# Joining two attention stages of a decoder block into one program block, with the passage between them split by token tile

## What was changed

Both attention stages stand in one block, so no engine waits for all others between them. What was a single passage is now done tile by tile: the second stage's order holds the residual add, the statistics, the norm, the high and low halves, and the projection of the queries, each for one tile of 128 tokens, and `cross_orders` places its other work around them. The PSUM banks of the last output projections and of the context projections are laid out anew, and the last output projection of tile 0 and tile 1 comes before the last context projection. The query weights' high and low halves are formed in the first stage. The rebuilt w1 and the first raw part of the next weights are loaded before the first stage ends; the last part's store comes after the stacking of the queries. The clearing of semaphores by GpSimd is done beside the second stage. The reciprocal of the running sums is replaced by Ln and Exp(-x) on ScalarE and one Newton step in two VectorE operations, with one table set for Ln and Exp loaded by hand. The rebuilding operations are spread otherwise: 37 up to the end of the first unit (34 before), 95 in the three further units (83 before) and 18 in the tail by `TAIL_OPS` (21 before, with the remaining 12 of the 150 between the context's values and the last residual add). SBUF tiles are moved so that those of both stages can be alive together.

```diff
+        def out_bank(l, t):
+
+            return pj[:, 0 if l < LAST else t, :] if l >= LAST - 1 else po[:, t, :]
+
+        def context_bank(i):
+            return mid[:, i - 1, :] if i > 1 else pj[:, 1, :]
+
+        s.close()
+        feed = Feed(of_feed)
+        rebuilding = Rebuilding(nc, nf4, wt, nf4_step, part_in, inv_done, deq_in)
+        left = Left(context, feed, rebuilding)
...
+            def load_first_raw():
+
+                first, c0 = ATT_PARTS // PARTS, PART * (ATT_PARTS % PARTS)
+                sp.dma_start(feed.raws[:, first, c0:c0 + PART], a["w"][first, :, c0:c0 + PART]).then_inc(across.first_in, 16)
+
+            def load_first_weight():
+                for k in range(PARTS):
+                    sp.dma_start(feed.raws[:, 0, PART * k:PART * (k + 1)], nf4_out[k]).then_inc(across.w1_in, 16)
...
@@ -434,11 +523,14 @@
             parts(3)
             load_context()
             parts(4)
+            sp.wait_ge(o_ready, TILES * UNITS)
+            load_first_raw()
+            sp.wait_ge(nf4_stored, 16 * PARTS)
+            load_first_weight()
             stack_keys()
-            parts(*range(5, ATT_PARTS))
-            sp.wait_ge(nf4_stored, 16 * ATT_PARTS)
-            sp.wait_ge(k_stacked, 16 * 8)
-            sp.wait_ge(values_in, 16 * 4)
+            parts(*range(5, ATT_PARTS - 1))
+            sp.wait_ge(squared, 8 * UNITS)
+            left.parts, left.k_stacked, left.nf4_stored, left.y_ready = parts, k_stacked, nf4_stored, y_ready
...
+            def inverse_guess(n):
+
+                act.wait_ge(cum_ready, n + 1)
+                after(act, prob_enz, n - 1)
+                nc.scalar.activation(enz[:, n % 2], ps[:, 0, :].rearrange("p (t m) -> p t m", t=4), ACT.Ln).then_inc(logs_done, 1)
+                act.wait_ge(logs_done, n + 1)
+                nc.scalar.activation(enz[:, n % 2], enz[:, n % 2], ACT.Exp, scale=-1.0).then_inc(guessed, 1)
...
             def unit(n):
                 m, l = n - 1, n - 2
                 if l >= 0:
                     take_out(l)
                 act.wait_ge(clipped, n + 1)
+                if n == 0:
+                    nc.scalar.preload_act_table_set("natural_log_exp_and_others")
                 nc.scalar.activation(es[:, n % 2], es[:, n % 2], ACT.Exp).then_inc(es_done, 1)
                 if m >= 0:
                     turned_ok(m)
@@ -511,12 +613,15 @@
                     turned_qv(m)
                 if n:
                     values(n, 0)
+                inverse_guess(n)
+                if n:
                     squares(m)
                     values(n, 1)
...
+            nc.scalar.preload_act_table(ACT.Silu)
...
             turned_qv(LAST)
+            high_keys(0)
+            act.wait_ge(values_in, 16 * 4)
+            nc.scalar.activation(region.wq_h[:], context.wq[:], ACT.Copy).then_inc(across.wq_hi, 1)
             squares(LAST)
-            high_keys(0)
+            take_out(LAST)
             high_keys(1)
-            take_out(LAST)
...
+            pool.wait_ge(across.wq_hi, 1)
+            G.tensor_tensor(region.wq_l[:], context.wq[:], region.wq_h[:].bitcast(F32), ALU.subtract).then_inc(across.wq_lo, 1)
...
             def inverse_sums(n):
-                dve.wait_ge(cum_ready, n + 1)
-                after(dve, prob_enz, n - 1)
-                V.reciprocal(enz[:, n % 2], ps[:, 0, :].rearrange("p (t m) -> p t m", t=4)).then_inc(enz_done, 1)
+
+                dve.wait_ge(guessed, n + 1)
+                total = ps[:, 0, :].rearrange("p (t m) -> p t m", t=4)
+                V.scalar_tensor_tensor(total, total, -1.0, enz[:, n % 2], ALU.mult, ALU.mult).then_inc(corrected, 1)
+                dve.wait_ge(corrected, n + 1)
+                V.scalar_tensor_tensor(enz[:, n % 2], total, 2.0, enz[:, n % 2], ALU.add, ALU.mult).then_inc(enz_done, 1)
...
@@ -819,13 +917,15 @@
                 rotate(0, 3)
                 rebuild(1)
                 rope_add(0, 1)
-                rebuild(6)
+                rebuild(1)
                 a_evac(0, 0)
                 a_evac(0, 1)
-                inverse_sums(0)
+                rebuild(2)
                 a_evac(0, 2)
                 a_evac(0, 3)
-                rebuild(4)
+                rebuild(2)
+                inverse_sums(0)
+                rebuild(8)
...
 
             def unit(n):
                 m, l = n - 1, n - 2
@@ -853,7 +953,9 @@
                 rebuild(2)
                 w2_evac(m, 2)
                 w2_evac(m, 3)
+                rebuild(3)
                 inverse_sums(n)
+                rebuild(1)
                 mean_squares(m)
                 a_evac(n, 0)
...
@@ -883,37 +985,29 @@
             for n in range(1, UNITS):
                 unit(n)
             ok_chain(LAST)
-            rebuild(3)
+            rebuild(TAIL_OPS[0])
             ok_sum(LAST)
             ok_eps(LAST)
             add_out(LAST - 1, 0)
-            rebuild(3)
+            rebuild(TAIL_OPS[1])
+            take_context(0)
+            for i in range(4):
+                w2_evac(LAST, i)
+            low_keys(0)
+            rebuild(TAIL_OPS[2])
+            last_squares(0)
+            rebuild(TAIL_OPS[3])
+            last_squares(1)
+            gated(LAST, (0,))
+            gated(LAST, (1,))
             add_out(LAST - 1, 1)
-            rebuild(2)
-            w2_evac(LAST, 0)
-            w2_evac(LAST, 1)
-            rebuild(1)
-            w2_evac(LAST, 2)
-            w2_evac(LAST, 3)
-            rebuild(5)
-            last_squares(0)
-            rebuild(2)
-            take_context(0)
-            gated(LAST, (0,))
-            last_squares(1)
             take_context(1)
-            rebuild(1)
-            gated(LAST, (1,))
+            rebuild(TAIL_OPS[4])
+            low_keys(1)
             take_context(2)
-            low_keys(0)
-            low_keys(1)
-            take_context(3)
-            rebuild(4)
             values_of_context(0)
-            values_of_context(1)
-            rebuild(NF4_OPS * ATT_PARTS)
-            add_out(LAST, 0)
-            add_out(LAST, 1)
+            rebuild(TAIL_OPS[5])
+            left.add_out, left.take_context, left.values_of_context, left.added = add_out, take_context, values_of_context, added
...
@@ -1088,35 +1182,45 @@
                         last = nc.tensor.transpose(po[:, h, tt * P:(tt + 1) * P], gs[:, t, head * P:(head + 1) * P], ident[:])
                     last.then_inc(ogT_ready, 1)
 
-            def project_out(l):
+            def project_out_tile(l, t):
                 pe.wait_ge(wo_in[l % 2], 16 * (l // 2 + 1))
                 pe.wait_ge(ogf_done, 2 * l + 2)
+                if l == LAST - 1 and t == 0:
+                    pe.wait_ge(v_done, TILES * UNITS - 1)
+                if l == LAST - 1 and t == 1:
+                    pe.wait_ge(added, TILES * l + 1)
+                if l == LAST and t == 0:
+                    pe.wait_ge(added, TILES * l)
+                if l == LAST and t == 1:
+                    pe.wait_ge(kv_taken, 2)
+                i = 0
+                for b in range(2):
+                    for h in range(2):
+                        cols = slice((2 * b + t) * P, (2 * b + t + 1) * P)
+                        last = mm(out_bank(l, t), ogf[:, h, cols], wo[:, l % 2, 2 * b + h, :], start=i == 0, stop=i == 3)
+                        i += 1
+                last.then_inc(y_ready, 1)
...
             def project_context(i):
                 if i == 0:
                     pe.wait_ge(keys_in, 16 * 4)
                     pe.wait_ge(v_done, TILES * UNITS)
+                if i == 1:
+                    pe.wait_ge(kv_taken, 1)
                 if i == 2:
                     pe.wait_ge(values_in, 16 * 4)
                 if i < 2:
                     for c in range(2):
-                        last = mm(pj[:, i, :], wk_t[:, c, i * P:(i + 1) * P], cx[:, c, :], start=c == 0, stop=c == 1)
+                        last = mm(context_bank(i), wk_t[:, c, i * P:(i + 1) * P], cx[:, c, :], start=c == 0, stop=c == 1)
                 else:
-                    pe.wait_ge(kv_taken, i - 1)
                     for k in range(2):
                         q = 2 * (i - 2) + k
                         for c in range(2):
-                            last = mm(pj[:, i - 2, k * 256:(k + 1) * 256], cx[:, c, q * P:(q + 1) * P], wv_t[:, c, :], start=c == 0, stop=c == 1)
+                            last = mm(context_bank(i)[:, k * 256:(k + 1) * 256], cx[:, c, q * P:(q + 1) * P], wv_t[:, c, :], start=c == 0, stop=c == 1)
                 last.then_inc(kv_ready, 1)
 
...
-            project_out(LAST - 1)
+            project_out_tile(LAST - 1, 0)
+            project_context(0)
             transposes_qv(LAST)
             for i in range(4):
                 weights2(LAST, i)
             outputs(LAST, 0)
             outputs(LAST, 1)
-            project_context(0)
+            project_out_tile(LAST - 1, 1)
             project_context(1)
+            out_transposes(LAST)
             project_context(2)
```

(190 more changed lines are left out.)

216 lines of the change are left out of this document (114 added, 102 removed).

## The program it belongs to

```python
x = x + self_attention(layernorm(x))         # 16 heads of 128, Wq, Wk, Wv, Wg, Wo; 64 slots per head
x = x + cross_attention(layernorm(x), ctx)   # 16 heads of 16, Wq, Wk, Wv of 256 x 256
x = x + ffn(layernorm(x))                    # silu(x w1) * (x w2) then w3, d_ff 1408

# in self attention, per head:
s   = clip(hs @ Ws1.T @ Ws2.T + bs2, -32, 32)
es  = exp(s)
enz = exp(-cumlogsumexp(s, over tokens))     # = 1 / (running sum of es)
ok  = enz * (mask(q k^T * scale) @ es)
W2  = mask((softmax(ok) * enz) @ es^T)
o   = W2 @ v;  out = (rms_norm(o) * silu(g)) @ Wo.T

# in the ffn, each weight is first quantised to 4 bits by blocks of 64 and rebuilt:
w   = NF4[nearest(w / blockmax)] * requantised_blockmax
```

## The kernel as it stood

| | before |
|---|---|
| median of 3 executions | 420.12 us (420.11 to 449.27) |
| profiled execution, its own time | 418.36 us |
| its span on the slowest core | 416.8 us |
| busy in the span: PE, DVE, ACT, POOL | 355.3, 332.8, 139.9, 29.4 us |
| PE busy in 240 to 260, 260 to 280, 280 to 300 us | 14.47, 7.09, 17.68 us |
| DVE busy in the same | 17.84, 13.72, 19.37 us |
| ACT busy in the same | 3.41, 6.08, 19.83 us |
| mean granted TensorE clock in the same | 0.98, 0.59, 0.50 |
| mean granted TensorE clock, 300 to 320 us and after | 0.91, then 1.00 |

### Profiler output for the unedited kernel

The page is one execution under the profiler, slowest core; times in us unless marked ns, Lnnn a source line. Parts: engine busy times, 40 slices in busy tenths (PEclk is TensorE's granted clock), DMA queues, the critical chain, the costliest instruction groups (busy, mean ns, idle before and its releaser), DMA issues. The chain is left out here.

```text
span 416.8 us, 5904 instructions; the slowest of 8 cores (409.4 to 416.8 us)
## 1 busy us (share of the span) xinstructions
PE 355.3 (85%) x1720; PEld 218.1 (52%) x1720; DVE 332.8 (80%) x491; ACT 139.9 (34%) x219; POOL 29.4 (7%) x51
## 2 busy tenths in 40 slices
PE   0798699759989999999998785068999999999995
PEld 0443248647766586658764652044333334377774
DVE  1196967997997999899987889679979999997322
ACT  0211012001112111311032130249958999883220
POOL 1002000001101020102013020200000010010000
PEclk9999699959989999999999699565599999999999
DMA  6749799763162021005024048569000000000001
GB/s 191 257 139 291 243 284 339 132 217 136 56 216 103 1 110 62 2 1 171 2 79 106 35 58 94 145 190 258 27 2 25 4 25 28 2 26 2 0 2 50
DMA packets 14834, 42.83 MB, mean 103 GB/s; under 512 B 5016, under 2 KB 5728, under 8 KB 12116
## 3 DMA queue, kind: packets, MB, share of 16 engines
q1 hardware_dynamic: 14228, 41.90, 34.5%
q10 hardware_dynamic: 576, 0.56, 0.5%
HBM read 35.31 MB, written 2.91 MB: 92 GB/s over the span
## 5 line engine op out<-in xcount | busy, mean ns | idle before, releaser
L986 PE MATMUL a_pj<-a_xT,ae_chunks 128*128 128x256 f32 x256 | 59.7, 390 | 0.0
L986 PEld LDWEIGHTS a_pj<-a_xT,ae_chunks 128*128 128x128 f32 x256 | 49.0, 196 | 7.1 <-issue 0.2
L1913 DVE TENSOR_REDUCE x_mx<-x_pairs 128x2 f32<-128x1024 f32 x32 | 37.8, 1217 | 3.6 <-PE x_pairs L2060 3.6
L940 PE MATMUL a_pj<-ae_chunks,a_xT 128*128 128x512 f32 x64 | 33.8, 687 | 7.2 <-DMA ae_chunks<-in_wg 5.3
L2103 PE MATMUL x_ps<-x_planes,q_identb 128*128 128x512 bf16 (+1 forms) x144 | 39.7, 373 | 0.2
L1671 ACT ACTIVATE x_E<-x_pairs 128x1024 f32<-128x1024 f32 x32 | 32.3, 1032 | 7.3 <-PE x_pairs L2081 7.2
L940 PE MATMUL a_pj<-ae_wv,a_xT 128*128 128x512 f32 x64 | 29.2, 601 | 0.4 <-DVE a_rm L660 0.4
L940 PEld LDWEIGHTS a_pj<-ae_chunks,a_xT 128*128 128x128 f32 x64 | 13.7, 222 | 25.7 <-issue 25.7
L2103 PEld LDWEIGHTS x_ps<-x_planes,q_identb 128*128 128x128 bf16 x144 | 13.2, 99 | 26.5 <-issue 20.2
L660 DVE TENSOR_TENSOR a_rm<-a_pj,a_rope 128x1024 f32<-128x1024 f32 x16 | 19.5, 1219 | 3.9 <-PE a_pj L986 3.9
L2060 PE MATMUL x_pairs<-c_K,x_Q 53*128 53x512 f32 x64 | 18.9, 602 | 3.8 <-DMA x_Q<-xo_q_low 2.6
(11 more groups left out here) (209 smaller groups left out, 656.3 us busy)
## 6 DMA issues: line engine op xcount, KB each, us to landing
ae_chunks<-in_wqk SPq DMA_DIRECT2D x8, 1024.0 KB, 11.0
ae_chunks<-in_wg SPq DMA_DIRECT2D x4, 1024.0 KB, 9.4
ae_wv<-in_wv SPq DMA_DIRECT2D x4, 1024.0 KB, 8.6
a_wo<-in_wo SPq DMA_DIRECT2D x4, 1024.0 KB, 8.2
a_lev<-in_w SPq DMA_DIRECT2D x3, 704.0 KB, 6.7
a_aw<-in_w SPq DMA_DIRECT2D x3, 704.0 KB, 6.8
a_wt<-in_w SPq DMA_DIRECT2D x6, 352.0 KB, 3.1
weights_scratch<-a_wt SPq DMA_DIRECT2D x6, 352.0 KB, 4.3
```

The source lines that it names most:

```text
L940: last = mm(pj[:, t, :], xT[:, c, t * P:(t + 1) * P], w[:, c, :], start=c == 0, stop=c == C - 1)
L986: last = mm(pj[:, j % 2, b * T:(b + 1) * T], w[:, c, j * P:(j + 1) * P], xT[:, c, :], start=c == 0, stop=c == C - 1)
L1913: V.reduce_max(mx[:, u % 2, at:at + 9:8], place_of("score", u, p), AX_X).then_inc(pm_done, 1)
```

## A guess before measuring

The prediction took a chain of short operations between the attention stages, with no engine the limit, as what the change acts on. Its sum was 420 - 11 - 2 - 4 = 403 us, with 394 to 412 in 8 cases of 10.

## On the chip

The edit cost 0.71% of the run time.

The changed kernel took 424.15 us (median of 9 executions, 420.9 to 439.64) and the kernel before 420.11 us (median of 10 in the same comparison). The ratio is 1.0071, with a 95% interval of 1.004 to 1.0103: slower by 0.7%, or 3.0 us.

The account below looks back on a forecast made before the run.

Parts of the forecast that it names:

- The step that failed: the passage: Between the attention stages: 23.6 us from last output projection to first score, about 12 to 13 us remaining, 11 us less.
- tile 0 goes ahead: In the passage: tile 0 runs before tile 1, taking away half of the query projection's 3 us.
- 2 us less from its tail: End of first stage: two context projections move behind or between output tiles, last unit's weighted rows skip rebuilding; 2 us.
- the Newton form of the inverse sums: First stage: saves 8 us of VectorE, paying for twelve rebuilding operations of about 9 us; the stage should stay level.
- strongest way to the other side: First stage: ScalarE's order and inserted rebuilding delay masks TensorE needs; 5 us lost per unit, giving 422 us; no separate chance.
- an earlier start is kept: Second stage: all three engines nearly full from 280 us on, so time saved in the passage stays saved.
- The further 4 us expected of early transposes and a longer full clock: Transposes of w1 and first counts fill the passage; TensorE, less idle, may hold full clock longer; 4 us less.

## Afterwards

### Why the prediction was wrong

**The outcome and its main cause.** The forecast was 403 us, faster by over 2%; the kernel took 424.15 us against 420.11, slower by 0.7% (3.0 us). The cause is one wait. In VectorE's fixed order the scaling of a raw weight part comes ahead of the layer norm of the first token tile (a tile is 128 of a core's 256 tokens), and the part's load is issued on a queue behind the stacking of the keys. VectorE waits for it 10.5 to 11.3 us on every core, with the tile's statistics done. With that load issued ahead of the stacking, and nothing else of the work changed but a guard for reused memory, the kernel took 417.52 us and was faster than before (ratio 0.9907, interval 0.9865 to 0.9948). With the scaling alone moved behind the norm, in one engine's order, it took 418.27 us (ratio 0.9943). By the ratios the kernel gains 6.9 and 5.4 us when the wait is gone, more than the whole measured loss of 3.0 us.

**The step that failed: the passage.** The passage runs from the end of the last output projection of self attention to the first score of cross attention. The prediction laid the durations of the tile steps end to end (12 to 13 us behind the last output projection) and took 11 us off the 23.6 us of before. Measured were 29.0 us in the mean of the cores. The sum put the wait for other work at nothing: the changed order of operations holds the scalings of raw weight data, and the second part's load stays behind the stacking of the keys, but the prediction asked of each step only how long it takes and not what stands in front of it on its engine, nor when its data lands. In the kernel before, the same load was issued at 265.6 us and used at 277.4 us, behind the norms and the first low half of the queries, so its landing was hidden. These are its rows, with TensorE's wait between them:

```profile
265.58 0.43 SPq L1613 DMA_DIRECT2D xr_raws<-in_w  x1
...
269.93 1.28 PE L1957 MATMUL x_pairs<-xo_xh,xo_wq_h 128*128 128x512 f32 x2 [14.29 <-ACT xo_xh L1642]
...
277.44 1.62 DVE L140 TENSOR_TENSOR xr_raws<-xr_raws,n_inv 128x1408 bf16<-128x1408 bf16 x1
```

The Trainium skill, PSUM — Partial Sum Buffer, section Engine vs sequencer instructions, says that the queues of ScalarE, VectorE and GpSimdE are strict FIFO; the trace agrees, with the norm starting 11.4 us after its inverse root was there, behind the scaling.

**The same term was mis-sized even without the wait.** With the early load the passage is 20.4 us, not 12 to 13. The rows of one core give 5.4 us from the projection's end to the add of tile 1 (weight work and the steps of tile 0 stand before it; the sum had none), 9.3 us for the steps (8.4 in the sum), and 6.4 us for issue and landing of the queries' stack (3.6 in the sum). Of the landing, 1.9 us is traffic: with the third weight's 1408 KB issued behind the stack, and not ahead of it, the passage was 18.5 us. So "tile 0 goes ahead" hardly held: in the changed kernel its half of the projection ended near 248.5 us (an estimate, half-way through that group of matmuls from 244.96 to 251.99 us), and its add began at 252.77 us.

**What held: the first stage.** The first stage is the part from the first exponential to the end of the last output projection. Forecast was 2 us less from its tail, and that the twelve rebuilding operations moved into it are paid for by the Newton form of the inverse sums (Ln and Exp on ScalarE and two VectorE operations in place of a VectorE reciprocal). The first stage is 2.9 us shorter. With the VectorE reciprocal put back the kernel took 432.8 us, 8.6 us more, and the first stage 7.0 us more. The forecast's strongest way to the other side, 5 us lost in each unit by ScalarE's order, did not happen: on the slowest core TensorE waited for a corrected inverse once, 3.6 us. The time did end on the slower side, but by a way that the forecast did not name.

**What held in part: an earlier start is kept.** With the load of the raw weight part issued early the passage fell by 8.6 us, the second stage by 1.0 us, and the mean span by 9.8 us, so nothing was given back. The reason given, that all three engines are nearly full from 280 us on, holds only to 300 us; from 320 to 416 us of the kernel before it is TensorE alone, busy for 91.0 of 96 us, against 68.3 us of VectorE and 59.6 us of ScalarE. The further 4 us expected of early transposes and a longer full clock had no row behind them, and did not come: the second stage was 138.5 us in the mean, against 137.6 before. TensorE was not idle for less time: it stood for 14.56 us ahead of the projection of the queries on the slowest core, as it had before the change (14.29 us). Even with the load issued early, where it stood for only 4.6 us there on every core, the second stage took 137.5 us in the mean. In the changed kernel TensorE's granted clock was 0.50 in 260 to 270 us on the slowest core, and three cores stayed at half clock past 300 us and needed 141.1 to 141.6 us where the others needed 136.7 to 136.9. The slowest core was one of the three.

**What stays open.** The early load and the late scaling differ by 1.5 us by their ratios, whose intervals overlap, and by 1.9 us in the first stage, where the two programs differ in nothing but that load's place; single cores of one execution differ there by more (185.2 to 187.6 us, and 185.9 to 190.9 us), so no finer claim is made. Not tried was an order of all three engines made together, which alone could show what the passage can reach. Why some cores keep the half clock longer was not isolated.

### What to carry to other kernels

A chain through engines with fixed orders is not the sum of its durations: for each link look up the instruction ahead of it on its engine and when that one's data lands, and for a load its place in the queue. A wait for data that isn't urgent, placed ahead of work that is, can cost most of its length. Here a wait of 10.5 to 11.3 us made the passage 8.6 us longer than it was with the load early, and one of 7.1 to 8.3 us for another weight, whose load was put behind the stacking of the queries, went with a second stage 10.8 us longer. When a change moves loads and instructions together, hold each first use against the landing measured with that queue's real contents, and change the orders of all engines together: with the tile steps put first on two engines only, the third waited 7.2 us and the kernel lost 7.9 us.

### What the runs showed of the hardware

- The copies that stack the keys, from SBUF to SBUF with rows spread over other partitions, are slow for their size: six of 256 KB, with two of 80 KB from HBM (1.7 MB in all), kept the DMA engines over nine tenths busy from 245 to 261 us at mostly 104 to 142 GB/s, while loads of weights reached over 400 GB/s right after. A load of 352 KB behind them landed after 14.2 us.
- A VectorE reciprocal of 128x512 float32 from PSUM takes 3.35 us, and two VectorE operations of 0.69 us with two of ScalarE (0.60 and 0.63 us) replace it. The Trainium skill, ScalarE: Activation LUTs, section Table sets: the hidden batching unit, lists a table set that holds both exp and ln; in this kernel it is loaded once, and the exchange is worth 4.5 to 8.6 us of the time for four of them.
- After the passage TensorE's granted clock stays low although it is busy: in 290 to 300 us two cores of one execution had clocks of 0.52 and 0.50 with TensorE busy for 8.73 and 8.83 us, and in 300 to 310 us the one had 1.00 and the other still 0.50. The second stage of the latter was 4.9 us longer.
